# FFN layer norm: statistics from four 32-row products in column groups, spread over the partitions by VectorE copies

### What is the reference?

```python
def _ln_t(v, eps=1e-05):
    m = jnp.mean(v, axis=-1, keepdims=True)
    s = jnp.var(v, axis=-1, keepdims=True)
    return (v - m) / jnp.sqrt(s + eps)
...
h = jax.nn.gelu(jnp.einsum('td,hd->th', xt, in_weight) + in_bias, approximate=False)
out = jnp.einsum('th,ho->to', h, out_weight)
...
t = t + _L1_ffn_ref(_ln_t(t), L1_ffn_in_weight, L1_ffn_in_bias, L1_ffn_out_weight)
```

### Which lines change?

The 512 columns of `xs` are cut into four groups of 128. Each is multiplied by a 128x32 slice of the same matrix and lands in another 32 partitions of the PSUM tile, all in columns 0 to 127 (`tile_position` names the columns of the array). Root, transposes and reciprocal then work on 128 columns. Sixteen VectorE copies of 32x128 bring the mean, out of PSUM, to all 128 partitions and 512 columns of `mean_wide`; sixteen more, within SBUF, bring the inverse to `inv_wide`. The mean's copies stand after step 4 of VectorE's list, the inverse's directly ahead of `normalise` at step 8.

```diff
@@ -66,9 +66,9 @@
     return tile[:, :].rearrange("p (b c) -> p b c", c=ROW)[:, :, 0]
 
 
-def over_columns(column):
-
-    return column[:, :, None].broadcast_to([P, BANK // ROW, ROW])
+def over_columns(column, width=BANK):
+
+    return column[:, :, None].broadcast_to([P, width // ROW, ROW])
 
 
 def image_tile(dram, image, lo=0, n=NPIX):
@@ -1670,6 +1670,9 @@
     LAG = 2
     NH, NG, NS = 3, 3, 4
     EPS = 1e-5
+    GROUPS = P // ROW
+    GROUP = BANK // GROUPS
+    SPREADS = GROUPS * GROUPS
     ctx = ExitStack()
     with ctx:
         N = Names(nc, ctx, "c")
@@ -1682,9 +1685,11 @@
         d = N.sb("d", [P, KC, BANK])
         sq = N.sb("sq", [P, KC, BANK])
         xs = N.sb("xs", [P, BANK])
-        std = N.sb("std", [P, BANK])
-        std_turned = N.sb("std_turned", [P, BANK])
-        std_col = N.sb("std_col", [P, BANK // ROW])
+        mean_wide = N.sb("mean_wide", [P, BANK])
+        inv_wide = N.sb("inv_wide", [P, BANK])
+        std = N.sb("std", [P, GROUP])
+        std_turned = N.sb("std_turned", [P, GROUP])
+        std_col = N.sb("std_col", [P, GROUP // ROW])
         z = [[half[:, :, p * BANK:(p + 1) * BANK] for half in S.halves_of_z()] for p in range(2)]
         g = [N.sb(f"g{k}", [P, BANK]) for k in range(NG)]
         gs = [[N.sb(f"gs{k}{s}", [P, BANK], F16) for s in range(2)] for k in range(NS)]
@@ -1704,6 +1709,8 @@
         stored = [N.sem(f"stored{p}") for p in range(2)]
         folded = N.sem("folded")
         mean_ready = N.sem("mean_ready")
+        mean_spread = N.sem("mean_spread")
+        inv_spread = N.sem("inv_spread")
         centred = N.sem("centred")
         squared = N.sem("squared")
         var_ready = N.sem("var_ready")
@@ -1760,17 +1767,22 @@
 
         @block.tensor
         def _(pe):
+            def group_means(dst):
+                for c in range(GROUPS):
+                    last = nc.tensor.matmul(dst[c * ROW:(c + 1) * ROW, 0:GROUP], mean_w[:, 0:ROW],
+                                            xs[:, c * GROUP:(c + 1) * GROUP], start=True, stop=True,
+                                            tile_position=(0, c * ROW))
+                return last
+
             def mean(t):
                 pe.wait_ge(folded, 4 * (t - 2) + 2)
-                wait(pe, centred, t - 2)
-                nc.tensor.matmul(stat[0][:, :], mean_w[:, :], xs[:, :], start=True, stop=True
-                                 ).then_inc(mean_ready, 1)
+                wait(pe, mean_spread, SPREADS * (t - 2))
+                group_means(stat[0]).then_inc(mean_ready, 1)
 
             def var(t):
                 pe.wait_ge(folded, 4 * (t - 2) + 4)
                 wait(pe, std_ready, t - 2)
-                nc.tensor.matmul(stat[1][:, :], mean_w[:, :], xs[:, :], start=True, stop=True
-                                 ).then_inc(var_ready, 1)
+                group_means(stat[1]).then_inc(var_ready, 1)
 
             def up(t, p, m):
                 u = t * MC + m
@@ -1823,12 +1835,23 @@
         def _(dve):
             nc.vector.memset(eps[:, :], EPS).then_inc(const_set, 1)
 
+            def spread(dst, src, done):
+                for q in range(GROUPS):
+                    for c in range(GROUPS):
+                        nc.vector.tensor_copy(dst[q * ROW:(q + 1) * ROW, c * GROUP:(c + 1) * GROUP],
+                                              src[c * ROW:(c + 1) * ROW, 0:GROUP]).then_inc(done, 1)
+
+            def spread_mean(t):
+                dve.wait_ge(mean_ready, t - 1)
+                wait(dve, centred, t - 2)
+                spread(mean_wide, stat[0], mean_spread)
+
             def centre(t, p):
-                dve.wait_ge(mean_ready, t - 1)
+                dve.wait_ge(mean_spread, SPREADS * (t - 1))
                 wait(dve, zlo_ready, t - 2)
                 wait(dve, zhi_ready, t - 2)
                 nc.vector.tensor_tensor(d[:, :, :], x[p][:, :, :],
-                                        stat[0][:, None, :].broadcast_to([P, KC, BANK]),
+                                        mean_wide[:, None, :].broadcast_to([P, KC, BANK]),
                                         ALU.subtract).then_inc(centred, 1)
 
             def invert(t):
@@ -1837,13 +1860,18 @@
                 dve.wait_ge(inv_ready, 3 * (t - 2) + 1)
                 nc.vector.reciprocal(std_col[:, :], one_column(std_turned)).then_inc(inv_ready, 1)
                 dve.wait_ge(inv_ready, 3 * (t - 2) + 2)
-                nc.vector.transpose(std[:, :], over_columns(std_col)).then_inc(inv_ready, 1)
+                nc.vector.transpose(std[:, :], over_columns(std_col, GROUP)).then_inc(inv_ready, 1)
+
+            def spread_inverse(t):
+                dve.wait_ge(inv_ready, 3 * (t - 2) + 3)
+                wait(dve, z_ready, t - 2)
+                spread(inv_wide, std, inv_spread)
 
             def normalise(t):
-                dve.wait_ge(inv_ready, 3 * (t - 2) + 3)
+                dve.wait_ge(inv_spread, SPREADS * (t - 1))
                 dve.wait_ge(squared, t - 1)
                 nc.vector.tensor_tensor(d[:, :, :], d[:, :, :],
-                                        std[:, None, :].broadcast_to([P, KC, BANK]),
+                                        inv_wide[:, None, :].broadcast_to([P, KC, BANK]),
                                         ALU.mult).then_inc(z_ready, 1)
 
             def low(t, p):
@@ -1883,10 +1911,13 @@
                     if first and m + 1 < MC:
                         out_low(m + 1)
                     if not first and not last:
+                        if m == 4:
+                            spread_mean(t + 1)
                         if m == 5:
                             centre(t + 1, 1 - p)
                         if m == 8:
                             invert(t + 1)
+                            spread_inverse(t + 1)
                             normalise(t + 1)
                         if m == 10:
                             low(t + 1, 1 - p)
@@ -1918,8 +1949,8 @@
 
             def root(t):
                 act.wait_ge(var_ready, t - 1)
-                wait(act, z_ready, t - 2)
-                nc.scalar.activation(std[:, :], stat[1][:, :], ACT.Sqrt, bias=eps[:, 0:1]
+                wait(act, inv_spread, SPREADS * (t - 2))
+                nc.scalar.activation(std[:, :], stat[1][:, 0:GROUP], ACT.Sqrt, bias=eps[:, 0:1]
                                      ).then_inc(std_ready, 1)
 
             def high(t, p):
```

### What does the profiler show before the change?

One profiled execution on the slowest core, in us unless ns is written; L12 is line 12 of the kernel. 1 busy time (PEld: TensorE's weight loads), 2 busy tenths in 40 slices (PEclk: granted clock), 3 DMA queues, 4 the chain that ended last, 5 costly groups with the idle time before them and its releaser, 6 DMA issues. The chain is left out here.

```text
span 2653.3 us, 83473 instructions
## 1 busy us (share of the span) xinstructions
PE 2511.7 (95%) x35824; PEld 1308.1 (49%) x35824; DVE 1879.1 (71%) x2393; ACT 1541.6 (58%) x2649; POOL 1493.0 (56%) x1152
## 2 busy tenths in 40 slices
PE   4899889999999999999999999988999999999999
PEld 3555445555555555555555555544444444444444
DVE  6898688898998998898998988986333333333332
ACT  2444246776677677676777766777544445444443
POOL 2566457888887788788788788788111011010110
PEclk9899999999999999999999999999999999999999
DMA  3223142113112131131131131120110010110100
GB/s 122 75 107 143 62 116 60 34 35 106 34 48 93 34 100 45 37 111 39 37 106 34 40 107 42 35 100 3 69 48 24 24 47 24 37 34 24 47 24 24
DMA packets 68546, 154.58 MB, mean 58 GB/s; under 512 B 13553, under 2 KB 17582, under 8 KB 68206
## 3 DMA queue, kind: packets, MB, share of 16 engines
q1 hardware_dynamic: 68206, 149.63, 17.7%
HBM read 60.74 MB, written 37.75 MB: 37 GB/s over the span
## 5 line engine op out<-in xcount | busy, mean ns | idle before, releaser
L1371 DVE TENSOR_REDUCE b_mxp<-b_mx 128x4 f32<-128x2048 f32 x384 | 876.8, 2283 | 90.4 <-PE b_mx L1219 87.5
L1505 ACT ACTIVATE s_stage<-b_st 128x512 f32<-128x512 f32 x864 | 490.3, 598 | 276.0 <-PE b_st L1203 265.4
L1615 POOL TENSOR_TENSOR b_pair<-s_stage 128x512 f32<-128x512 f32 x384 | 504.0, 1332 | 189.3 <-ACT s_stage L1505 188.2
L1203 PE MATMUL b_st<-b_qst,b_kst 97*32 97x256 f16 (+3 forms) x11280 | 562.7, 277 | 18.0 <-ACT b_ex L1505 6.0
L1860 DVE TENSOR_TENSOR c_gs<-c_g,c_gs 128x512 f16<-128x512 f32 x192 | 132.9, 692 | 486.4 <-ACT c_gs L1940 486.4
L1505 ACT ACTIVATE b_ex<-b_st 128x512 f32<-128x512 f32 x672 | 388.6, 598 | 90.4 <-PE b_st L1203 70.9
L1203 PEld LDWEIGHTS b_st<-b_qst,b_kst 97*32 97x32 f16 (+3 forms) x11280 | 249.4, 95 | 331.9 <-ACT s_stage L1505 117.0
L1785 PE MATMUL c_hid<-s_z,c_wi 128*128 128x512 f16 x1728 | 405.8, 380 | 6.5 <-DVE c_wi L1898 6.5
L1800 PE MATMUL c_acc<-c_gs,c_wo 128*128 128x512 f16 x1728 | 404.0, 379 | 0.0
L1615 POOL TENSOR_TENSOR b_pair<-b_ex 128x512 f32<-128x512 f32 x288 | 360.4, 1280 | 1.6 <-ACT b_ex L1505 1.5
L1936 ACT ACTIVATE c_g<-c_hid,c_bias 128x512 f32<-128x512 f32 x192 | 131.4, 685 | 364.1 <-PE c_hid L1785 363.9
(11 more groups left out here) (191 smaller groups left out, 3140.7 us busy)
## 6 DMA issues: line engine op xcount, KB each, us to landing
s_first_x<-after_conv SPq DMA_DIRECT2D x9, 1536.0 KB, 9.8
b_qst<-b_staged0q SPq DMA_DIRECT2D x192, 64.0 KB, 2.0
b_kst<-b_staged0k SPq DMA_DIRECT2D x192, 64.0 KB, 2.0
b_v<-b_vstaged SPq DMA_DIRECT2D x24, 512.0 KB, 3.5
after_attention<-s_first_x SPq DMA_DIRECT2D x8, 1536.0 KB, 6.1
c_x<-after_attention SPq DMA_DIRECT2D x16, 768.0 KB, 5.4
out<-c_ob SPq DMA_DIRECT2D x16, 768.0 KB, 6.6
s_next_x<-after_conv SPq DMA_DIRECT2D x7, 1536.0 KB, 7.7
```

What stands on the lines that cost most here:

```text
L1203: last = nc.tensor.matmul(st[n % NST][c:c + tile, j * QUERIES:(j + 1) * QUERIES], kst[g][0:depth, s, kt * P + c:kt * P + c + tile], qst[g] ...
L1371: nc.vector.reduce_max(mxp[x % 2][:, w // 2, :, w % 2], mx[:, :, :], AX_X).then_inc(mx_taken, 1)
L1505: nc.scalar.activation(ex[u % 2][e][s][:, :], st[n % NST][:, :], ACT.Exp, scale=SCALE).then_inc(exp_ready, 1)
L1615: nc.gpsimd.tensor_tensor(pair[u % 2][s][:, :], ex[u % 2][0][s][:, :], ex[u % 2][1][s][:, :], ALU.add).then_inc(pair_ready, 1)
```

### What were the times without the change?

| what | value |
|---|---|
| median of 3 executions | 2652.11 us (2651.7 to 2655.0) |
| the profiled execution: time, span | 2655.09 us, 2653.3 us |
| share of the span: TensorE, VectorE, ScalarE, GpSimd | 95%, 71%, 58%, 56% |
| first mean product of the FFN stage, the last | 1939.2 us, 2567.8 us |
| stretch of 2000.00 to 2048.35 us (about one tile): VectorE, ScalarE busy | 16.80 us, 21.81 us |
| granted TensorE clock in it | 1.00 |
| waits of TensorE from 1990 to 2600 us | none listed |
| transposes by VectorE, mean of one: 128x512, 128x256, 128x32 | 711, 433, 212 ns |
| reciprocal of 128x16 | 254 ns |
| three evictions `c_ob` of 128x512 out of PSUM, one after another | 1.88 us, of 0.68 us each |
| root, 128x512 | 688 ns |
| in the tile of the rows below: mean product starts; centring | 2181.10 us; 2186.09 to 2187.84 us |
| in the same: `gelu_low` of step 5; GpSimd's last addition of squares ends | 2185.48 us; 2192.52 us |

### What was predicted before the run?

The prediction took TensorE to bound the FFN stage: from 2652 us, cheaper statistics products give back 14 us and waits behind the inverse's copies cost 10 us, making 2648 us, range 2639 to 2668 us.

### Did it help?

The edit cost 0.73% of the run time.

The kernel with the change takes 2672.91 us (median of 4 runs, 2672.39 to 2676.55) against 2653.17 us before (4 runs): a ratio of 1.0073, 95% interval 1.0061 to 1.0084. By the medians it is 19.7 us slower. (The ratios here are estimates over all the runs and differ a little from the quotient of the two medians, 1.0074.)

The account below looks back on a forecast made before the run.

Parts of the forecast that it names:

- TensorE bounds the stage, and the products become cheaper: FFN stage: TensorE lists no wait; a statistics product shrinks from 0.86 to 0.35 us, 28 times, giving 14 us back.
- The inverse's copies lengthen the chain to the next tile beyond its slack: Normalising multiplication ends 2.0 us later against 1.3 us of slack; TensorE waits 0.7 us in 14 tiles, 10 us.
- The mean's copies cost nothing: Before the variance product: copies end about 3.3 us after the mean product, slack is 1.1 us; nothing counted.
- The sum: Whole kernel: 2652 - 14 + 10 = 2648 us.
- The way to a slower kernel: Copies 0.30 us apart: waits of 2.2 and about 0.5 us, 38 against 14 us, 2676 us; slower had chance 0.28.

### Why was the prediction wrong?

The change made the kernel slower, 2672.91 us against 2653.17 us (ratio 1.0073, interval 1.0061 to 1.0084), where 2648 us was forecast with a range up to 2668 us. The main cause: thirty-two VectorE copies of 32x128 per tile stand on the chains to TensorE's next work, and each costs 0.25 to 0.32 us. The two chains have little slack: before, the low half of z (the second of the two float16 tiles into which the normalised input is split) ended 1.3 us before the next tile's first product read it, and GpSimd's last addition of squares 1.1 us before the variance product. With the copies left out and all else kept the kernel took 2646.59 us beside 2656.26 us before, and TensorE waited for nothing; with the same amount of data written by four copies of 512 columns instead of sixteen of 128 it took 2642.76 us beside 2655.07 us. (In both most tokens get the statistics of others.)

- **TensorE bounds the stage, and the products become cheaper.** Right in kind. A statistics product in four column groups costs 0.45 us instead of 0.86 us; the prediction had taken 0.35 us. The gain is 28 x 0.41 = 11.5 us, not 14 us, and without any copies the stage was 11.2 us shorter than before.
- **The inverse's copies lengthen the chain to the next tile beyond its slack.** Right in mechanism: the copies, the normalising multiplication, the high half of z, step 10's gelu and its low half, the low half of z, and then TensorE's first product. **The size was the step that failed: "128 columns I put at 0.20 to 0.21 us, so 3.3 us".** Sixteen copies within SBUF took 3.96 us, 0.25 us from start to start. Root, transposes and reciprocal gave back 1.2 us, not 1.3 us. So the normalising multiplication comes 2.80 us later than before, not 2.0 us, and TensorE loses 1.63 us per tile instead of 0.7 us: 22.8 us, not 10 us. Of this, 0.15 us is the time from the end of the low half (2216.87 us) to TensorE's start (2217.02 us), which the slack of 1.3 us had left out. With the inverse's copies alone left out the stage was 22.7 us shorter than with all of them.
- **The mean's copies cost nothing.** Wrong, by the same step. Out of PSUM sixteen copies took 5.06 us, 0.32 us apart. They hold up the low half of step 5's gelu on VectorE, then the centring, the squares and GpSimd's sum, which ends 0.62 us after TensorE is ready for the variance product: 0.58 us in 14 tiles, 8.1 us. With copies of 32 columns, whose row took 3.46 us, the variance product did not wait.
- **The sum.** 22.8 + 8.1 - 11.5 = 19.4 us, measured 19.7 us.
- **The chains were right, the pace was not.** With sixteen copies of 32 columns in each place the rows took 3.46 and 3.23 us, about the 3.3 us that the prediction had priced, and the kernel took 2653.39 us beside 2655.07 us before (ratio 0.9996, interval 0.9987 to 1.0006), with 0.89 us lost per tile at the next tile's first product and none at the variance product.
- **The way to a slower kernel** was named for its true reason, a copy of 0.30 us from start to start, with 2676 us. That the total came so near is partly luck: it had 2.2 us of wait behind the inverse's copies, measured 1.63 us, and 14 us of gain, measured 11.5 us. It should have been the likeliest case. Four operations of 32 columns started 0.20 us apart and three evictions of 512 columns 0.60 us apart; a straight line between them gives 0.28 us at 128 columns. The prediction took the 0.20 us as a floor that a copy of 128 columns would hardly leave. Measured at 32, 128 and 512 columns, a copy costs a fixed 0.19 us and its columns on top, 1.04 ns each out of PSUM and 0.51 ns within SBUF. At 128 columns the fixed part is 60% of the time out of PSUM and three quarters within SBUF. The copies' increments are little of it: with one increment for sixteen copies each took 17 ns less, and 11.8 of the 19.3 us stayed lost.

The Trainium skill, "Advanced Engine Details and Errata", section "The Read-Write Bubble", says that on ScalarE and VectorE the memory's latency shows between instructions and not within a tile, and advises tiles of 512 or 1024 elements. The traces agree in direction: 2048 columns in sixteen copies out of PSUM took 5.06 us, in four 2.84 us. The Trainium skill, "TensorEngine Tiling (Array Packing)", section "PSUM Bottleneck", warns that packing the array speeds up TensorE and not the way out of PSUM. Here that way grew even longer: 0.41 us was saved on a product, and 5.06 us of copying out of PSUM put behind the mean's, which VectorE had read out of PSUM in the centring itself.

### What carries over to other kernels?

Packing a small product into column groups leaves its result on other partitions, and getting it back took here one copy for each pair of source and target group: price the count, with the fixed time of each (here 0.19 us) and its columns, before the bytes. A small saving on the bounding engine is worth only what the chains around it can spare; read the slack of every chain that the change lengthens, from the end of its last operation and less the signal's own time, and make the pace of a new row of small instructions a line through two measured widths, not the smaller of them. Even that was rough here: it gave 0.28 us where 0.25 us was measured within SBUF and 0.32 us out of PSUM, and its upper point was the evictions', which overlapped (0.60 us apart, where copies of 512 columns out of PSUM were 0.72 us apart).

### What did the runs show of the hardware that was not expected?

- A wait of TensorE can cost more than itself. With the copies kept and the statistics products at full width TensorE waited 2.4 us in each of 14 tiles, and after 7 of them the next 18 products took 5.58 us instead of 3.88 us, with a granted clock of 0.69 on the mean of that stretch, a mixture of the two levels 1.2 and 2.4 GHz: 11.9 us in all, in the one execution profiled. The waits of about 1.5 us in the kernel after the change were never followed by that; its clock is 1.00 in every stretch of 50 us from 1940 to 2640 us.
- Copies of 32 partitions never overlapped: with an increment each they started 0.03 us after the end of the one before, at 32, 128 and 512 columns, and 0.01 us after it without. Three evictions of 128 partitions by 512 columns, with an increment each too, overlapped by 0.08 us. What makes the difference stays open. The two differ in more than the number of partitions: each copy starts at other partitions than the one before it, in its input, its output or both, and each eviction at partition 0, and no run separates these.
- Eight float32 products of 128 columns in four column groups took 0.36 us to the start of the next product (2186.80 to 2187.16 us), 45 ns each, after a pause of 0.09 us; sixteen of 256 columns in the attention stage took 55 ns each. Halving the columns gave back 10 ns of 55.
